# Two attention layers over 16 graphs: store semaphores by tile, query 1 in two parts, den weights on ScalarE, query 2 ahead of value 1

### What does this kernel compute?

```python
h = jnp.maximum(_layernorm(x, axis=-1), 0.0)
# layer 0: masked dot-product attention, 6 heads of 64
q, k, v = _heads(h @ Wq + bq), _heads(h @ Wk + bk), _heads(h @ Wv + bv)
probs = softmax(q @ k.T / 8 + where(adj, 0, NEG))
x = x + merge(probs @ v) @ Wf + bf
h = jnp.maximum(_layernorm(x, axis=-1), 0.0)
# layer 1: graph attention, 12 heads of 32
hh = einsum('bnd,ade->bane', h, W)
th = tanh(hh)
attn = leaky_relu(th @ w_src + swap(th @ w_dst), 0.2)
attn = softmax(where(adj, attn, -999))
feat_out = elu(merge(attn @ hh + b))
gate = sigmoid(h @ H_w.T + H_b)
x = x + gate * feat_out + (1 - gate) * h
```

### What does the change do?

The output stores get a semaphore for each tile, and each residual waits for its own. Query 1 is computed in two parts, one chunk of three ahead of the last transposition of the second norm. The writes to `u_den` move from VectorE to ScalarE, with a semaphore `den_ready` that TensorE waits for before the first step. Query 2 is computed before the aggregation and value 1 after its second step, where they stood the other way round; the copies on ScalarE and VectorE that empty them, the gate's tanh, the copies of sums and the shifts of graph b + 2 move to other steps. On ScalarE and VectorE the first high and low halves of the second norm's transposed tiles come earlier.

```diff
-TANH_AT = {2: 1, 3: 2, 6: 3}
+TANH_AT = {2: 0, 4: 1, 7: 2, 8: 3}
...
-             ("gate", 0), ("gate", 1), ("v", 0), ("top", 0), ("gate", 2), ("gate", 3), ("v", 1), ("q", 2), ("num", 1)]
+             ("gate", 0), ("gate", 1), ("v", 0), ("top", 0), ("gate", 2), ("gate", 3), ("q", 2), ("v", 1), ("num", 1)]
...
-        out_stored = sem("out_stored")
+        out_stored = [sem("out_stored%d" % t) for t in range(TT)]
...
@@ ScalarE, layer2
                 norm2(b, 1)
+                turned_high(b, 1, 0)
                 norm2(b, 2)
                 norm2(b, 3)
-                turned_high(b, 1, 0)
...
-                tanh_gate(b, 0)
+                for g in range(NG):
+                    ins = nc.scalar.activation(u_den[:, :, g, :, g], uqT[:, :, g * HG:(g + 1) * HG], ACT.Copy)
+                ins.then_inc(den_ready, 1)
 
                 for n in range(STEPS):
                     last_maxima(b, n)
                     if TT - 1 <= n < 2 * TT - 1:
                         bank_adj(b, n - TT + 1)
-                    if more and n == 1:
+                    if more and n == 3:
                         value(b + 1, 1)
                     if n in TANH_AT:
                         tanh_gate(b, TANH_AT[n])
-                    if more and n == 4:
+                    if more and n == 1:
                         qk_hi_copy(b + 1, 2, "q")
-                    if n % TT == 1 and n > 1:
+                    if n % TT == 2 and n > 2:
                         sums_copy(b, n // TT - 1)
@@ VectorE
-                if t == 0:
-
-                    dve.wait_ge(out_stored, START + b * 16 * TT)
+                dve.wait_ge(out_stored[t], START + b * 16)
...
                 shifts(b, 1, TT - 1)
+                turned_low(b, 1, 0)
                 if more2:
                     for t in range(1, TT):
                         tile_stats(b + 2, 0, t)
-                turned_low(b, 1, 0)
...
-                for g in range(NG):
-                    ins = nc.vector.tensor_copy(u_den[:, :, g, :, g], uqT[:, :, g * HG:(g + 1) * HG])
                 gate_sum(b, 3)
 
                 for n in range(STEPS):
                     edges(b, n)
-                    if more2 and n == 3:
-                        for t in range(TT):
-                            shifts(b + 2, 0, t)
-                    if more and n == 5:
+                    if more and n == 3:
                         qk_low(b + 1, 2, "q")
+                if more2:
+                    for t in range(TT):
+                        shifts(b + 2, 0, t)
@@ TensorE
+            def query_part(g, p, chunks):
+                if chunks[0] == 0:
+                    bank_free(pe, g, "q", p)
+                ins = three(bank_of(g, "q", p)[:], cols(w_hi["wq"], p * P), cols(w_lo["wq"], p * P),
+                            whole(hT_hi[0]), whole(hT_lo[0]), chunks)
+                if chunks[-1] == FC - 1:
+                    mark_full(ins, g, "q", p)
...
                 if n == 0:
                     pe.wait_ge(ctx_ready, (b + 1) * NPAIR)
+                    pe.wait_ge(den_ready, b + 1)
...
                 turn_norm(b, 1, 2)
+                if more:
+                    query_part(b + 1, 1, range(0, 1))
                 turn_norm(b, 1, 3)
                 if more:
-                    query_key(b + 1, 1, "q")
+                    query_part(b + 1, 1, range(1, FC))
...
                 if more:
-                    values(b + 1, 1)
+                    query_key(b + 1, 2, "q")
 
                 for n in range(STEPS):
                     if more and n == STEPS - 1:
                         scores(b + 1, 0, 0)
                     aggregate(b, n)
                     if more and n == 1:
-                        query_key(b + 1, 2, "q")
+                        values(b + 1, 1)
```

More of the change, by code:

```diff
@@ L277, in build @@
         nq_ready = sem("nq_ready")
+        den_ready = sem("den_ready")
         logits_used = sem("logits_used")
@@ L389, in store @@
                     settle(sp)
-                    sp.dma_start(out[b, t * P:(t + 1) * P, :], xres[:, t]).then_inc(out_stored, 16)
+                    sp.dma_start(out[b, t * P:(t + 1) * P, :], xres[:, t]).then_inc(out_stored[t], 16)
             def next_res(b):
@@ L439, in _ @@
             store(B - 1)
-            sp.wait_ge(out_stored, START + B * 16 * TT)
+            for t in range(TT):
+                sp.wait_ge(out_stored[t], START + B * 16)
         @block.gpsimd
         def _(pool):
-            prime(pool, out_stored, out_ready, gated, last_edge_ready)
+            prime(pool, *out_stored, out_ready, gated, last_edge_ready)
             nc.gpsimd.memset(mhalf[:], -0.5).then_inc(pool_setup, 1)
@@ L1204, in _, with three @@
             pe.wait_ge(consts_in, 16 * NCONST)
-            def three(ps, l_hi, l_lo, r_hi, r_lo):
-                for c in range(FC):
+            def three(ps, l_hi, l_lo, r_hi, r_lo, chunks=range(FC)):
+                for c in chunks:
                     for i, (l, r) in enumerate(((l_hi, r_hi), (l_hi, r_lo), (l_lo, r_hi))):
```

### What does the profiler show before the change?

The page is one execution under the profiler, slowest core; times in us unless marked ns, Lnnn a source line. Parts: engine busy times, 40 slices in busy tenths (PEclk is TensorE's granted clock), DMA queues, the critical chain, the costliest instruction groups (busy, mean ns, idle before and its releaser), DMA issues. The chain is left out here.

```text
span 1692.7 us, 34107 instructions
## 1 busy us (share of the span) xinstructions
PE 1582.0 (93%) x12064; PEld 985.6 (58%) x12064; DVE 1420.8 (84%) x3258; ACT 1036.0 (61%) x2135; POOL 1161.7 (69%) x1398
## 2 busy tenths in 40 slices
PE   6799999999999999999999999999999999999975
PEld 4474746747465574655747466584655747466461
DVE  4778898888989879898888989889898888988867
ACT  2647566574766747567574766747567574766634
POOL 3547677676767768677677766768677677766756
PEclk9899999999999999999999999999999999999998
DMA  6010210302122030210302112030210302102011
GB/s 186 20 70 2 76 51 21 106 2 76 51 51 76 1 105 21 76 51 16 112 1 76 51 48 79 2 97 30 76 51 11 116 2 76 51 26 82 1 49 52
DMA packets 77815, 90.76 MB, mean 54 GB/s; under 512 B 37840, under 2 KB 73296, under 8 KB 73552
## 3 DMA queue, kind: packets, MB, share of 16 engines
q1 hardware_dynamic: 77648, 88.59, 16.2%
HBM read 67.33 MB, written 12.85 MB: 47 GB/s over the span
## 5 line engine op out<-in xcount | busy, mean ns | idle before, releaser
L470 POOL TENSOR_SCALAR arena<-arena,rinv 128x512 f32<-128x512 f32 x384 | 283.0, 753 | 173.7 <-DVE rinv L882 173.7
L635 ACT ACTIVATE arena<-sm,nmax 128x512 f32<-128x512 f32 x384 | 273.3, 714 | 95.8 <-DVE nmax L876 95.7
L876 DVE CUSTOM_DVE_ANT_0 sm<-score,mask 128x512 f32<-128x512 f32 x384 | 247.6, 686 | 49.8 <-PE score L1265 47.9
L513 POOL TENSOR_TENSOR arena<-arena,adjT 128x512 f32<-128x512 f32 x192 | 223.7, 1169 | 84.4 <-ACT arena L672 79.6
L1353 PE MATMUL acc<-arena,u_den 128*3 128x512 f32 x1536 | 201.7, 594 | 0.0
L1298 PE MATMUL acc<-arena,v_tok 128*64 128x512 f32 x768 | 194.7, 611 | 0.8 <-ACT arena L641 0.8
L1281 PEld LDWEIGHTS work<-ident_f,arena 64*128 64x128 f32 x2560 | 100.3, 140 | 107.2 <-DVE arena L886 55.5
L1347 PE MATMUL acc<-arena 128*32 128x512 f32 x1024 | 136.9, 606 | 21.6 <-DVE arena L929 20.0
L477 POOL TENSOR_TENSOR rstd<-var,mhalf 128x1 f32<-128x1 f32 x128 | 68.9, 551 | 119.9 <-DVE var L838 119.9
L672 ACT ACTIVATE arena<-arena,uqT 128x512 f32<-128x512 f32 x192 | 138.8, 723 | 6.3
L886 DVE COPY arena<-work 128x512 f32<-128x512 f32 x160 | 109.5, 684 | 35.2 <-PE work L1281 33.9
(11 more groups left out here) (186 smaller groups left out, 4299.2 us busy)
## 6 DMA issues: line engine op xcount, KB each, us to landing
arena<-r_scratch SPq DMA_DIRECT2D x16, 1024.0 KB, 4.6
sm<-r_scratch SPq DMA_DIRECT2D x16, 1024.0 KB, 6.7
x_in<-in_x SPq DMA_DIRECT2D x16, 768.0 KB, 4.5
xb<-in_x SPq DMA_DIRECT2D x16, 768.0 KB, 4.6
out_x<-xres SPq DMA_DIRECT2D x64, 192.0 KB, 1.9
adj_u<-in_adj SPq DMA_DIRECT2D x16, 256.0 KB, 2.9
adjT<-adj_b SPq DMA_TRANSPOSE x64, 2.5
arena<-in_wk SPq DMA_DIRECT2D x1, 576.0 KB, 6.6
```

The costliest lines, as they stand in the source:

```text
L470: nc.gpsimd.tensor_scalar(pr, pr, rinv[:, p, t, i:i + 1], 1.0, ALU.mult, ALU.mult).then_inc(probs_ready, 1)
L513: nc.gpsimd.tensor_tensor(edge_at(n, HG - 1), t_ring[:, n % 2], adjT[:, n % TT], ALU.mult).then_inc(last_edge_ready, 1)
L635: nc.scalar.activation(probs[p % 2 * 2 + i][:, t], sm[:, n % NSM], ACT.Exp, scale=-1.0, bias=nmax[:, p, t, i:i + 1], accum_out=rsum[:, p, ...
L876: mark_drained(nc.vector.tensor_tensor_reduce(sm[:, n % NSM], bank_of(g, "s", p, t, i)[:], mask[:, t], 1.0, 3.0e38, ALU.add, ALU.min, nmax ...
```

### What were the times without the change?

| what | value |
|---|---|
| median of 3 runs | 1693.16 us (1692.92 to 1693.3) |
| profiled execution, its own time | 1694.49 us |
| span of that execution | 1692.7 us |
| TensorE matmul busy | 1582.0 us, 93% |
| VectorE busy | 1420.8 us, 84% |
| GpSimd busy | 1161.7 us, 69% |
| ScalarE busy | 1036.0 us, 61% |

### What was predicted before the run?

The prediction took TensorE as 93% busy but following VectorE's edges in the aggregation. Of up to 1.7 us per graph it kept 1.25, about 19 us over 15 to 16 graphs, giving 1674 us, range 1662 to 1687.

### What happened to the run time?

Change in run time: -0.83%.

The kernel takes 1678.87 us (median of 4 runs, 1677.98 to 1682.3) for 1693.12 us of the kernel before in the same series: 14.25 us less, a ratio of 0.9917 with a 95% interval of 0.9903 to 0.993. The profiled execution took 1677.98 us, with a span of 1676.2 us.

A forecast was written before the change was run, and what follows sets the result against it.

The forecast's parts named there:

- VectorE's edges pace the aggregation: In the aggregation TensorE follows VectorE's 36 edge tiles per graph, about 0.665 us each; its waits for edges total 20.0 us.
- About 0.9 us from the copies, not their full 1.5: Den weights (1.50 us) leave VectorE ahead of its edges; gate product and spreads let edges start only about 0.9 us earlier.
- The four shifts behind the edges, counted with 0.83 us: In the aggregation, four shifts (0.83 us) move behind VectorE's edges, where it waits for scores anyway.
- Query 2 ahead of value 1 fills TensorE's wait: Before the aggregation's first step, query 2 (2.3 us) instead of value 1 (1.6 us) fills TensorE's wait for the first edges.
- 1.7 us gross, 0.45 us of it given up for ScalarE and GpSimd, 1.25 us left: Per graph, last edge up to 1.7 us earlier; 1.25 us left given ScalarE's wait for value 1 and GpSimd's close normalising.
- Query 1 in two parts counts nothing: Split fills the wait for the last normalised tile (8.8 us), but features still wait for VectorE's low halves; no gain counted.
- The stores count nothing: Per-tile store waits at the residual gain nothing, as the residual waited for its product.
- its way to the slower side: ScalarE's value 1 wait delays adjacency banks and GpSimd's last edges, net half a microsecond per graph: 1701 us; slower 0.07.

### Why was the prediction right, and which terms were off?

The kernel became 14.25 us faster (1693.12 to 1678.87 us), in the main because the writes of the denominator weights (`u_den`) left VectorE. With that move alone the kernel took 1680.5 us, 13.3 us less than the kernel before in the same series (1693.83 us). With everything but that move it took 1687.82 us, 5.0 us less than the kernel before in that series (1692.86 us). The forecast was 1674 us, between 1662 and 1687, so the direction and the range held. Times given as after the spread count from the first of the four matmuls that copy a row of `r_rows` to all partitions, from which a graph's edges are made.

**VectorE's edges pace the aggregation: right.** The forecast took VectorE's 36 edge tiles per graph as what TensorE follows. With the den weights moved and nothing else, the first edge came 1.03 us earlier (1.70 to 0.67 us after the spread), the last edge 0.84 us (VectorE waited 0.56 us for TensorE in between), and the end of the aggregation 0.84 us.

**About 0.9 us from the copies, not their full 1.5: right.** The gate's product became the limit, as foreseen; VectorE idled 0.41 us for it.

**The four shifts behind the edges, counted with 0.83 us: not collected in this kernel.** With the shifts back in the middle of the edges and the rest as in the changed kernel the time was 1679.19 us, and the last edge came at the same 25.62 us after the spread. The edges waited there for ScalarE's adjacency banks, so time freed on VectorE was not on the path. The size itself was sound, by an estimate from two traces: with ScalarE's copy of value 1 one step later VectorE ran from its first edge to its last without an idle stretch, as it did before the change, and the last edge came 1.80 us earlier than before the change. The first edge accounts for 1.03 us of that, and the 0.77 us left are what the shifts no longer take between the edges. No run put the shifts back in that kernel. Also, the shifts aren't free where they were put: four took 1.45 us instead of 0.83 us. In the changed kernel the wait for scores that follows took this up, with 0.15 us of idle time left, and no longer once GpSimd ran ahead (told under the hardware below).

**Query 2 ahead of value 1 fills TensorE's wait: right about the wait, and its worth was lost again.** In the changed kernel TensorE's waits for edges ahead of the first step fell from 20.0 us to one of 2.2 us. With value 1 still in front and only the den weights moved they added up to 12.9 us, and the aggregation still ended at 28.82 us after the spread, against 28.81 us in the changed kernel. That does not make the order worthless, as the changed kernel pays for ScalarE's wait in the same time (next step). Two kernels without that wait show its worth: with the old order of the two products and their copies, and the rest as in the changed kernel, the aggregation ended at 28.80 us, and with the new order and only ScalarE's copy of value 1 one step later at 27.87 us. In the old order VectorE waited 0.85 us in the middle of its edges for TensorE's step 2, which stood behind query 2 (2.3 us) instead of value 1 (1.6 us).

**1.7 us gross, 0.45 us of it given up for ScalarE and GpSimd, 1.25 us left: the loss was mis-sized.** A graph gained 0.85 us (the aggregation ended at 28.81 instead of 29.66 us). The gross was right: with ScalarE's copy of value 1 one step later the aggregation ended at 27.87 us, 1.79 us earlier than before the change, and the kernel took 1666.9 us. The mechanism named for the loss was right too, ScalarE waiting for value 1 at step 3, but it cost 0.94 us, not 0.45. The wait is 1.52 us; behind it ScalarE ran without a pause through steps 4 to 7 and its tiles and banks came last. TensorE, at about 1.72 us a step, was held up in steps 5 and 7 (0.30 and 0.40 us), and could not catch up with VectorE's edges before the end: it ended 3.19 us behind the last of them, instead of 2.75 us.

**Query 1 in two parts counts nothing: right.** The wait for the last normalised tile (8.8 to 1.7 us) turned into a wait for VectorE's low halves (12.8 to 22.3 us). Without the two graphs that waited for a store (next step), the stage from the output product to the features took 177.2 us in sum over the other 14 graphs before and 179.0 us after, and 178.3 us in the kernel with only the den weights moved, where this stage was left as it was. So nothing was gained, and at most 0.13 us a graph lost.

**The stores count nothing: too low, by about 3 us.** In most graphs the residual waits for its own product. But in the trace before, two residuals waited 5.1 us in sum for a store (2.0 and 3.1 us). One was in a graph whose stage took 14.43 instead of 12.62 us, the other in the last graph, whose stage took 13.67 us, and 12.21 us after. In the trace after, the residuals wait for no store, while the kernel with only the den weights moved again has graphs of 14.60 and 13.70 us. An estimate from the two graphs: 1.81 + 1.46 = 3.3 us in the whole kernel. No run tried the semaphores alone.

**Sum.** The aggregations of the 16 graphs took 13.1 us less in sum (471.96 to 458.88 us); the rest is within what single executions of the kernel after differ by (1677.98 to 1682.3 us). The forecast's 19 us were 5 too many, and its way to the slower side, ScalarE's wait costing more than VectorE gains, did not come, though the wait took 0.94 us per graph of what the change could give. The loss was twice its size in the forecast; that the total still lies in the range is owed to a range 25 us wide, and in part to the stores, which were counted with nothing.

### What carries over to other kernels?

When work leaves the engine that paces a stage, look at what each freed microsecond meets next: here a third of it met an unfinished product, and the rest of the rearrangement met a copy on ScalarE that stood one step too early. A copy that waits for a product should stand behind the work that others wait for; moving one line gave 12 us, nearly as much as the whole change. A wait that disappears from TensorE's list is not a gain until the end of the stage has moved; nor is a move worthless because the end stayed, when another wait has come in the same step. And parts need not add up: the den weights alone gave 13.3 us, all the rest alone 5.0 us, and both together 14.25 us.

### What did the runs show of the hardware?

VectorE's tiny shifts (128x1, two inputs, `mv` and `rstd`) took 146 to 156 ns each, 0.36 us for four, when they stood in the middle of the edges of the changed kernel. Behind the edges, with query 2 and value 1 in the old order, they met GpSimd's additions of two tiles in SBUF: 321 to 1047 ns each in one graph, and 1.34 to 1.37 us or 2.72 us for four, from graph to graph. The Trainium skill, "SBUF — State Buffer", section "Who interferes with whom", says that a VectorE instruction with two SBUF inputs contends with a GpSimd instruction that reads SBUF, and that the one that comes second waits until the first has ended. The trace agrees: in a graph with 2.72 us the four shifts ended at 1060.20, 1061.17, 1062.13 and 1062.60 us, and GpSimd's instructions at 1060.18, 1061.15, 1062.11 and 1062.59 us, so each shift ended just behind one of GpSimd's. Two of the four took 1.04 us, about one addition (3.91 / 4 = 0.98 us).

The copies that the change moved show something alike. In the kernel before, the three of 128x16 took 0.70, 0.17 and 0.81 us on VectorE, 1.50 us together, and the first and the third ended within 0.04 us of the end of a multiplication on GpSimd. On ScalarE each took about 0.21 us, 0.42 us together as they overlap.

With query 2 and value 1 in the old order, the times of one kernel spread over 13 us (1680.82 to 1693.81 us). One of these executions has a trace: five graphs had 2.72 us of shifts, and the stages behind the aggregations took 11.1 us more in sum than in the changed kernel (668.96 for 657.87 us). That the number of such graphs is what differs from execution to execution is likely and not shown. TensorE waited 1.7 us in the graphs with 2.72 us of shifts. In three of them the granted clock stayed at 1.00 and 1.5 us were lost. In two it fell from the upper of its two levels (2.4 GHz) to a mean of 0.74 and 0.76 over the 6 to 7 us from the wait on, matmuls of 0.34 us took 0.53 us, and 3.0 us were lost. What decides between the two was not tried.
